# A Mamba-style scan stage: the two parts of softplus are added on GpSimd instead of VectorE

## The edit

The sum of tile j+1 leaves VectorE and is made by GpSimd, behind the third of its four products of tile j. ScalarE writes the logarithm to the SBUF tile `spl` instead of PSUM, except for the first tile of a stage, whose sum VectorE still makes. GpSimd's loop covers the tiles 2 to 13 instead of 2 to 15, so that the last tile of a stage, which has no successor, is outside it.

```diff
-DELTA_AT = 3
+DELTA_AFTER = 2
...
                         if q == 1 and early >= 1:
                             gated(j - 1)
-
-                tiles(pool, states, 2, 16)
+                        if q == DELTA_AFTER and last is not True:
+                            pool.wait_ge(s_spl, m + 2)
+                            nc.gpsimd.tensor_tensor(delta[:, 1 - par, :], spl[:], delta[:, 1 - par, :], ALU.add)\
+                                .then_inc(s_delta, 1)
+
+                tiles(pool, states, 2, 14)
...
-                    nc.scalar.activation(ps[:, DL, :], spl[:], ACT.Ln, bias=1.0).then_inc(s_spl, 1)
+                    nc.scalar.activation(ps[:, DL, :] if isinstance(j, int) and j == 0 else spl[:], spl[:], ACT.Ln, bias=1.0).then_inc(s_spl, 1)
...
-                        if p == DELTA_AT and not last:
-                            make_delta(K, j + 1, 1 - par)
```

## The program it belongs to

```python
dt    = softplus(Wdt @ dt_in + dt_bias)          # per channel and token
u     = silu(conv(W_in_x @ x))
h[n]  = exp(dt * A[n]) * h[n] + (dt * u) * B[n]  # n = 0..15, sequential in t
y     = sum_n h[n] * C[n] + D * u
y     = y * silu(z)
```

## Baseline

| what | value |
|---|---|
| time, median of 3 runs (lowest, highest) | 3534.84 us (3532.77, 3537.1) |
| profiled execution: its time, its span | 3536.26 us, 3534.4 us |
| granted TensorE clock, mean | 0.944 |
| busy: TensorE, VectorE, ScalarE, GpSimd | 88%, 73%, 44%, 51% |
| VectorE's sum of the softplus parts (L1734) | 43.1 us, 64 times, 673 ns each |
| GpSimd's products with B (L1179) | 1160.4 us, 256 times, 4534 ns each |
| GpSimd's folds (L1164) | 325.1 us, 256 times, 1270 ns each |

### One profiled run, no edit

One profiled execution on the slowest core, in us unless ns is written; L12 is line 12 of the kernel. 1 busy time (PEld: TensorE's weight loads), 2 busy tenths in 40 slices (PEclk: granted clock), 3 DMA queues, 4 the chain that ended last, 5 costly groups with the idle time before them and its releaser, 6 DMA issues.

```text
span 3534.4 us, 30197 instructions
## 1 busy us (share of the span) xinstructions
PE 3113.0 (88%) x8668; PEld 1612.7 (46%) x8668; DVE 2568.9 (73%) x2715; ACT 1567.1 (44%) x2778; POOL 1805.7 (51%) x758
## 2 busy tenths in 40 slices
PE   3699999698799999988999999889999978778787
PEld 1344444486344444763444447634444433333275
DVE  2555553343899996459999964599999499999834
ACT  2232331243566664235666642356666343444321
POOL 6133120000688884008888840088888287877600
PEclk9799999899899999988999999889999989899898
DMA  8323410222011112440111124201111134334251
GB/s 221 64 60 84 83 24 24 89 97 88 16 46 46 46 46 84 153 140 25 46 46 43 42 91 152 84 25 46 46 49 47 65 102 132 101 127 138 75 187 71
DMA packets 112289, 278.74 MB, mean 79 GB/s; under 512 B 12678, under 2 KB 28608, under 8 KB 112064
## 3 DMA queue, kind: packets, MB, share of 16 engines
q1 hardware_dynamic: 102976, 244.00, 20.6%
q0 software_dynamic: 9216, 33.56, 4.9%
HBM read 239.76 MB, written 37.75 MB: 79 GB/s over the span
## 4 chain that ended last, share of the span: by engine, by line
PE 33%; DVE 28%; ACT 9%; issue 8%; POOL 1%; ACTq 1%; DVEq 1%; DMA 0%; POOLq 0%; SPq 0%
DVE l_ps L1817 19%; PE l_ps L1369 11%; PE l_ps L1206 11%; DVE l_g L1835 7%; PE l_ps L1342 4%; PE l_ps L1219 3%; PE l_ps L1296 3%; ACT l_ps L1589 2%; ACT L1490 1%; POOL l_dBu L1179 1%; ACT l_s L1444 1%; ACT l_spl L1446 1%; ACT l_taps L1456 1%; PE l_ps L1200 1%; ACT l_u L1490 1%
## 5 line engine op out<-in xcount | busy, mean ns | idle before, releaser
L1179 POOL TENSOR_TENSOR l_dBu<-l_s,l_rep 128x2048 f32<-128x2048 f32 x256 | 1160.4, 4534 | 58.5 <-DVE l_ps L1817 58.1
L1342 PE MATMUL l_ps<-l_g,l_ident 128*128 128x512 f32 x1536 | 790.0, 640 | 171.7 <-DVE l_g L1835 170.0
L1589 ACT ACTIVATE l_ps<-l_s,l_cols 128x512 f32<-128x512 f32 x1024 | 676.6, 683 | 438.2 <-DVE l_g L1835 405.9
L1219 PE MATMUL l_ps<-l_xT,l_ring 128*128 128x512 f32 x1536 | 701.2, 595 | 3.4 <-ACT l_u L1490 3.4
L1835 DVE TENSOR_TENSOR l_g<-l_ps,l_rep 128x1024 f32<-128x1024 f32 x512 | 625.4, 1221 | 27.8
L1817 DVE TENSOR_TENSOR_SCAN l_ps<-l_ps,l_state,l_dBu 128x512 f32<-128x512 f32 x512 | 630.5, 1275 | 4.9 <-ACT l_ps L1589 4.3
L1817 DVE TENSOR_TENSOR_SCAN l_ps<-l_ps,l_dBu 128x512 f32<-128x512 f32 x512 | 598.4, 1214 | 0.2
L1342 PEld LDWEIGHTS l_ps<-l_g,l_ident 128*128 128x128 f32 x1536 | 300.2, 202 | 607.0 <-issue 387.7
L1219 PEld LDWEIGHTS l_ps<-l_xT,l_ring 128*128 128x128 f32 x1536 | 287.9, 190 | 384.4 <-issue 382.2
L1171 POOL TENSOR_TENSOR l_s<-l_s,l_u 128x512 f32<-128x512 f32 x64 | 81.7, 1276 | 728.1 <-DVE l_rep L1789 728.1
L1164 POOL TENSOR_TENSOR l_g<-l_g 128x512 f32<-128x512 f32 x256 | 325.1, 1270 | 51.6 <-DVE l_g L1835 41.5
(11 more groups left out here) (221 smaller groups left out, 3922.6 us busy)
## 6 DMA issues: line engine op xcount, KB each, us to landing
l_ring<-in_w_in SPq DMA_DIRECT2D x128, 512.0 KB, 3.5
l_w_out_rows<-in_w_out SPq DMA_DIRECT2D x48, 512.0 KB, 3.7
l_ring<-in_w_out SPq DMA_DIRECT2D x88, 256.0 KB, 3.0
gated_y<-l_u SPq DMA_DIRECT2D x64, 256.0 KB, 2.1
l_yr<-gated_y SPq DMA_DIRECT2D x48, 256.0 KB, 2.6
l_g<-in_scales SPq DMA_DIRECT2D x24, 512.0 KB, 4.5
l_late_half<-in_w_out SPq DMA_DIRECT2D x40, 256.0 KB, 3.2
l_ring<-ffn_weights SPq DMA_DIRECT2D x40, 256.0 KB, 2.9
```

The costliest lines, as they stand in the source:

```text
L1179: nc.gpsimd.tensor_tensor(dBu[:, q % 2, :, :], du[:, par, :].unsqueeze(1).to_broadcast([P, 4, BANK]), rep[:, 4 * q:4 * q + 4, :], ALU.mult ...
L1219: ins = nc.tensor.matmul(ps[:, bank, :], ring[:, slot, P * k:P * k + P], xT[:, k, :], start=(k == 0), stop=(k == KT - 1))
L1342: ins = nc.tensor.matmul(ps[:, YB, :], ident[:], g[:, p % 4, n, :], start=(at_ == 0 and n == 0), stop=(at_ == 7))
L1589: nc.scalar.activation(ps[:, HB + n % 4, :], delta[:, par, :], ACT.Exp, scale=column(j, A_0 + n))\
```

## A guess before measuring

VectorE was taken to set the pace in the scan stages (busy 57.36 of 60 us in the last). Savings of 20 us in three steady stages and 5 in the last, 25 of 3534.8, gave 3510 us, between 3502 and 3521.

## Measured

Change in run time: -0.54%.

| what | before | after |
|---|---|---|
| time, median of 5 runs each (lowest, highest) | 3532.77 us (3531.34, 3537.1) | 3516.45 us (3511.21, 3519.57) |
| ratio after to before, 95% interval | | 0.9946 (0.9934 to 0.9958) |
| profiled execution: its time, its span | 3536.26, 3534.4 us | 3511.21, 3509.4 us |
| granted TensorE clock, mean | 0.944 | 0.947 |
| VectorE busy | 2568.9 us | 2542.1 us |

The account below looks back on a forecast made before the run.

Parts of the forecast that it names:

- The saving of a steady tile: Scan stages, VectorE: one sum less saves 0.45 us per tile (pair starts 4.08 to 3.63 us apart), not its 0.67 us.
- The three steady stages: First three scan stages, with steady tiles: 45 tiles of 0.45 us save 20 us.
- GpSimd has room in the first three stages: GpSimd's sum takes about 1.3 us and waits for nothing; about 0.9 us of slack stay before the fourth product's reader.
- The rival of 3584 us: Scan stages: VectorE's scans wait for GpSimd's later products, 60 tiles lose 49 us; slower by over 0.2% had chance 0.07.
- The last stage: Last, least regular scan stage: VectorE sometimes waits for other work, so three quarters of 15 x 0.45, 5 us saved.

## Looking back

### Why the prediction was right

The forecast was 3510 us, between 3502 and 3521, a gain of 25 us; the median came out at 3516.45, a gain of 16 us by the medians and 19 by the ratio. The mechanism, an instruction less on the engine that sets the pace, is what the profile shows; two terms of the sum were too large.

**The saving of a steady tile: right, to a hundredth.** The forecast said that VectorE gains 0.45 us per tile and not the 0.67 us that the sum lasted, because two pairs of scans with the sum between them started 4.08 us apart and without it 3.63. In the kernel after they start 3.63 us apart at that place. A steady tile went from 30.02 to 29.57 us in the second stage and from 29.08 to 28.63 in the first and third; the first tiles of a stage gained 0.37 to 0.39.

**The three steady stages: 20 us forecast (45 tiles of 0.45), 17.7 measured** (4.9, 6.6 and 6.2). The stretches between the stages gave 2.1 us more, which the forecast did not have and no run explains: luck for the total. The first stage is short of the others by its second tile: 30.31 us, where a tile of the same work in the third stage takes 29.1. TensorE's granted clock was low there, 0.62 between 937 and 941 us; six products with the identity took 5.49 us, the product for the next softplus came behind them, and VectorE waited 0.9 us for ScalarE's decay. In a profile of a kernel with the same first stage, and only the last stage's sums left on VectorE, the clock had risen by then (1.00), the six products took 4.22 us, and the stage took 457.0 us instead of 458.3.

**GpSimd has room in the first three stages: right.** The forecast gave it 1.3 us for the sum and 0.9 us of slack behind it. The sum took 1.29 us (1.3 forecast), and the fourth product ended 1.02 us ahead of its readers (0.9 forecast). With the sum made on neither engine, the first three stages were the same to 0.1 us, so GpSimd's 45 sums cost nothing in them. The rival of 3584 us, scans that wait for GpSimd, did not come about.

**The last stage: right in its sign, 5 us forecast, 1.5 measured.** This is the term that was mis-sized. The forecast took three quarters of the steady saving, because VectorE was busy 57 of 60 us there. The starts of the pair products show the account of the stage: 11 tiles give 0.4 us each and four give 0.6 each, 6.8 us in all, more than was counted. But the four tiles with a late layer norm lose 0.85, 0.83, 0.85 and 0.62 us, 3.2 in all. Its instruction reads and writes tensors in SBUF only, and it ended 0.54 to 0.56 us behind GpSimd's product, whether it had started 0.97 us ahead of the product's end (before) or 1.84 us (after); with the sum on GpSimd this product stands later, and the instruction took 2.38 us instead of 1.53 (2.15 in the last). With the sum made on neither engine it took 1.53 us again and the stage 3.1 us less. So GpSimd's sums were not free in the last stage: the forecast had looked only at whether their results come in time. The other 2 us went in the first two pairs of the tiles behind a layer norm and in single steps of 0.4 us. VectorE's waits in the stage, before and then after (L1739 and L1743 finish `y` with TensorE's sum, L1817 and L1821 are the scans, L1837 is the pair product; us in all, times, longest):

```profile
DVE l_u L1739 <- PE l_ps L1342: 11.9, 8, 2.6
DVE l_ps L1817 <- ACT l_ps L1589: 3.8, 8, 0.5
```

```profile
DVE l_u L1743 <- PE l_ps L1346: 11.8, 9, 2.6
DVE l_ps L1821 <- ACT l_ps L1593: 4.7, 10, 0.5
DVE l_g L1837 <- DVE l_ps L1821: 0.9, 2, 0.5
```

The waits for TensorE's sums stayed, and 1.8 us more went in waits of 0.5 us for ScalarE's decays and behind VectorE's own scans.

Taking the layer norm's wait away did not bring the gain back. Reading its input from PSUM, it took 1.32 us and the last stage still 510.6 us (510.7 with the change alone): VectorE's waits for TensorE's sums rose from 11.8 to 15.7 us. In two of the tiles behind a layer norm TensorE works without a gap for 20.7 us ahead of such a sum, so what VectorE saves there is waited for again; and with the norm from PSUM, where the granted clock was at the lower level at the start of this chain, the chain took 22.1 us in both tiles. These two stretches make 2.8 of the 3.9 us of waiting. Why they fell into that profile and not into that of the change is open. A busy share of 95% on VectorE had hidden that TensorE sets the pace in a part of the tiles.

**Main cause.** The kernel is 19 us faster by the ratio, 16 by the medians (3516.45 against 3532.77 us), because VectorE, which sets the pace of the scan stages, makes 60 sums fewer at 0.4 to 0.6 us each, about 27 us in the stages (45 x 0.45 and 6.8), of which 19.2 arrive: 17.7 in the first three stages and 1.5 in the last. The engine's move is the whole of it. With the logarithm in SBUF and the shorter loop of GpSimd, but the sum still on VectorE, the kernel took 3551 us, 0.56% more than before: with both operands in SBUF VectorE's sum and GpSimd's work held each other up, and the 60 sums took 915 ns each instead of 673.

### What to carry to other kernels

Price an instruction by the distance of its neighbours with and without it, not by its duration: 0.67 us were worth 0.45. Before work is moved to an engine beside a busy one, look not only at whether its results come in time but at what its longer run will then overlap: here an instruction that nobody had touched became 0.85 us longer. Where GpSimd works on SBUF most of the time, a PSUM operand for VectorE's sum was worth keeping (3551 us without it, 3535 with it), and when a sum moves to GpSimd, its operand should move to SBUF in the same step and not ahead of it.

### What the runs showed of the hardware

VectorE's tensor_scalar from SBUF to SBUF, and its forms with two tensors in SBUF, did not run beside an instruction of GpSimd: whichever started second ended late, and the profile shows the wait as a longer duration. A tensor_scalar of 128x1024 took 0.81 us while GpSimd was idle (in the stretches between the scan stages), 1.53 and 2.38 us when it started 0.97 and 1.84 us ahead of the end of a product of GpSimd, and 1.32 us from PSUM, in the middle of such a product. A scalar_tensor_tensor of the same width with both tensors in SBUF took 2.90 us, and a sum of 128x512 from SBUF up to 1.78 us instead of 0.67. GpSimd is held up as well: a fold took 1.72 us instead of 1.27 behind VectorE's sum from SBUF.

The Trainium skill, "SBUF — State Buffer", section "SBUF: two separate sides", says that VectorE and GpSimd take a shared pair of ports by an exclusive lock for a whole instruction, and that VectorE needs it in its two-port modes or, against a GpSimd instruction that reads SBUF, with two SBUF inputs. The traces agree on both kinds, with the 1.53 and 2.38 us of the tensor_scalar and the 2.90 and 1.78 us of the two-tensor forms; the statistics of the same layer norm, which read one SBUF tensor, took 0.67 to 0.68 us each beside GpSimd's instructions, as where GpSimd was idle (0.68).

The granted clock of TensorE fell to the lower level within single tiles. In one profile it was 0.59 behind 2.77 us of idle time, in another 1.00 behind the same idle time at the same place of the tile. One stretch of low clock was worth 1.2 to 1.4 us of a tile.
